# Expert rows gated and scatter-added onto the output, gathered rows turned by transposing transfers

**Trace summary.** The page is one execution under the profiler, slowest core; times in us unless marked ns, Lnnn a source line. Parts: engine busy times, 40 slices in busy tenths (PEclk is TensorE's granted clock), DMA queues, the critical chain, the costliest instruction groups (busy, mean ns, idle before and its releaser), DMA issues.

```text
span 1179.4 us, 25482 instructions
## 1 busy us (share of the span) xinstructions
PE 983.1 (83%) x7915; PEld 722.2 (61%) x7916; DVE 715.9 (61%) x1761; ACT 502.6 (43%) x992; POOL 514.3 (44%) x656
## 2 busy tenths in 40 slices
PE   6966679999999999998762259999999999999920
PEld 5644444555555555555331149989989998998820
DVE  6974346777878877888833833544544554454337
ACT  3522235666667767666641123323323333332300
POOL 5121200144445554555565334556555555555310
PEclk9975687988989989999975569999999999999965
DMA  8000101222322222333324011121222222121139
GB/s 233 1 1 9 36 28 38 74 85 91 98 92 91 91 91 92 99 102 99 110 72 99 0 37 58 60 78 63 74 76 77 66 71 80 62 71 53 36 120 326
DMA packets 86543, 92.64 MB, mean 79 GB/s; under 512 B 18032, under 2 KB 76688, under 8 KB 86352
## 3 DMA queue, kind: packets, MB, share of 16 engines
q1 hardware_dynamic: 76736, 68.78, 18.6%
q0 software_dynamic: 8400, 22.32, 6.2%
q10 hardware_dynamic: 1344, 0.74, 0.2%
HBM read 51.70 MB, written 27.00 MB: 67 GB/s over the span
## 4 chain that ended last, share of the span: by engine, by line
PE 70%; DVE 14%; issue 5%; DMA 3%; POOL 3%; ACT 3%; SPq 1%; DVEq 0%; POOLq 0%; ACTq 0%
PE acc L1968 18%; PE big L1958 17%; PE big L1734 6%; PE acc L1793 5%; DVE work L1250 4%; PE py L1727 3%; PE py L1705 3%; PE acc L1705 2%; PE big L1610 2%; PE px L1675 2%; PE big L1617 2%; PE px L1683 1%; PE py L1805 1%; PE px L1667 1%; DMA expert_w<-in_x 1%
## 5 line engine op out<-in xcount | busy, mean ns | idle before, releaser
L1025 ACT ACTIVATE work<-big,work 128x256 f32<-128x256 f32 x312 | 122.1, 475 | 276.3 <-DVE work L1490 234.8
L1968 PE MATMUL acc<-expert_w,work 128*128 x1872 | 213.7, 275 | 4.9 <-DVE work L1490 4.9
L1958 PE MATMUL big<-work,expert_w 128*128 128x256 f16 x1872 | 214.4, 275 | 2.9 <-ACT work L1018 2.9
L1250 DVE TENSOR_REDUCE work<-big 128x4 f32<-128x1024 f32 x128 | 155.7, 1217 | 89.0 <-PE big L1734 88.9
L1958 PEld LDWEIGHTS big<-work,expert_w 128*128 x1872 | 184.6, 99 | 26.5 <-issue 3.4
L1968 PEld LDWEIGHTS acc<-expert_w,work 128*128 128x128 f16 x1872 | 183.1, 99 | 26.9 <-issue 5.2
L1501 DVE SCALAR_TENSOR_TENSOR work<-acc,work 128x256 f32<-128x256 f32 x78 | 29.5, 419 | 193.1 <-PE acc L1968 193.1
L1734 PE MATMUL big<-work 64*128 64x256 f16 x1024 | 106.6, 296 | 20.1 <-DVE work L1250 15.5
L737 POOL DMA_INDIRECT y_rows<-work,sidx x78 | 87.2, 1117 | 47.3 <-POOL sidx L734 33.7
L1490 DVE TENSOR_TENSOR work<-work 128x1024 bf16<-128x1024 f32 x78 | 101.0, 1295 | 2.7
L730 POOL DMA_INDIRECT work<-m_rows,gidx x78 | 77.2, 989 | 45.0 <-POOL gidx L727 33.2
(11 more groups left out here) (319 smaller groups left out, 1691.7 us busy)
## 6 DMA issues: line engine op xcount, KB each, us to landing
work<-in_L_ffn_W SPq DMA_DIRECT2D x64, 256.0 KB, 2.8
work<-expert_w SPq DMA_DIRECT2D x96, 128.0 KB, 2.1
work<-y_rows SPq DMA_DIRECT2D x32, 256.0 KB, 4.2
h_rows<-expert_w SPq DMA_DIRECT2D x16, 256.0 KB, 2.2
x_rows<-expert_w SPq DMA_DIRECT2D x16, 256.0 KB, 2.5
m_rows<-work SPq DMA_DIRECT2D x16, 256.0 KB, 2.2
mats<-h_rows SPq DMA_DIRECT2D x32, 128.0 KB, 2.2
expert_w<-in_x SPq DMA_DIRECT2D x3, 1024.0 KB, 17.2
```

The source lines that it names most:

```text
L1025: last = s.activation(hf[:, f, :], big[:, half, k * TT:(k + 1) * TT], ACT.Gelu_apprx_tanh, bias=b1e[:, bass.ds(e * FC + f, 1)], scale=1.0 ...
L1250: v.tensor_reduce(mx[:, :, :, u].rearrange("p c r -> p r c"), big[:, 0, :].rearrange("p (r c k) -> p r c k", r=2, c=NS), AX.X, ALU.max, ne ...
L1958: last = t_.matmul(dst, w[:, bass.ds(e * (NC * F) + (c * F + f * P), P)], x[:, c, :], start=(n == 0 and c == 0), stop=(n == 2 and c == NC ...
L1968: last = t_.matmul(acc[:, 2 * t, :], x[:, f, t * P:(t + 1) * P], w[:, bass.ds(e * (FC * D) + f * D, D)], start=(f == 0 and n == 0), stop=( ...
```

**Starting point.**

| what | value |
|---|---|
| time, median of 3 runs (range) | 1184.43 us (1179.39 to 1184.86) |
| the profiled execution: its time, its span | 1181.15 us, 1179.4 us |
| PE busy, share of the span | 983.1 us, 83% |
| DVE busy | 715.9 us, 61% |
| POOL busy | 514.3 us, 44% |
| ACT busy | 502.6 us, 43% |
| chain that ended last, the largest shares | PE 70%, DVE 14%, issue 5%, DMA 3%, POOL 3% |
| granted TensorE clock, mean of the span | 0.872 of full speed |

**Reference program.**

```python
x = x + ctx @ Wo                                   # rows of the attention part
m = layernorm(x)                                   # T = 4096 rows of D = 256
probs = softmax(m @ Wg)                            # E = 8 experts
wts, idx = top_k(probs, 2); wts = wts / sum(wts)
h1 = gelu(m @ W1[e] + b1[e])                       # for each expert e; F = 1024
ye = h1 @ W2[e] + b2[e]
out = h + x + sum_k wts[k] * ye[idx[k]]            # h: the residual around the block
```

**Patch.** A token's two gate weights are now stored behind its row of m (8 bytes more), and come along with each gather. VectorE picks the right one of the two (`rows_in`), and multiplies the slot's rows and bias by it (`rows_out`). The scatter adds the rows onto the output in memory; the rows that only fill up a slot have an index out of bounds, and are dropped. What they are added to has been put there in the image stage: h by a plain store, x by an adding transfer that GpSimd issues. The combine stage, `y_rows`, and the addition of residuals in the expert stage are gone.

The gathered rows are no longer turned by TensorE. SyncE issues two transposing transfers for each slot (`turn`), from the gathered tile `xg` straight into `xT[u]`, of which there are now two; the copies out of PSUM on ScalarE and VectorE are gone.

```diff
-    h2_dram = dram("h2_rows", [T, D], F32)
-    x4_dram = dram("x4_rows", [T, D], F32)
-    m_dram = dram("m_rows", [T, 2 * D], F16)
-    y_dram = dram("y_rows", [2 * T + NSLOT, D], F32)
+    GW = 4
+    m_dram = dram("m_rows", [T, 2 * D + GW], U16)
+    sums = out.rearrange("i s d -> (i s) d")
...
     @block.sync
-            sp.dma_start(img(h2_dram)[i], h2).then_inc(h2_stored.sem, 16)
-        def store_x4(i):
-            x4_ready.wait(sp, i, 1)
-            sp.dma_start(img(x4_dram)[i], slot_of(i)).then_inc(x4_stored.sem, 16)
+            sp.dma_start(img(sums)[i], h2).then_inc(h2_stored.sem, 16)
...
+        sp.wait_ge(r_dve, ROUTE_GATES)
+        sp.dma_start(m_dram.rearrange("(j p) d -> p j d", p=P)[:, :, 2 * D:2 * D + GW], wts[:].bitcast(U16)).then_inc(gates_in, 16)
...
+        def turn(j, u):
+            x_in.wait(sp, j, 2)
+            up_done.wait_before(sp, j - 1, 2, alone=passed_sp)
+            for t in range(2):
+                sp.dma_start_transpose(xT[u][:, :, t * P:(t + 1) * P], xg[:, t, 0:2 * D].bitcast(U16)).then_inc(xT_in.sem, 16)
+            xT_in.wait(sp, j, 2)
+            sp.sem_inc(x_taken.sem, 1)
...
+        turn(0, 0)
+        turn(1, 1)
+        with sp.Fori(0, (NT - 3) // 2) as r:
+            for u in range(2):
+                turn(r * 2 + u + 2, u)
+                rows_stored(r * 2 + u)
+        turn(NT - 1, (NT - 1) % 2)
+        for j in range(NT - 3, NT):
             rows_stored(j)
-        def load_rows(r, k):
...
-        def store_out(r, k, region, first):
...
     @block.gpsimd
+        def add_x4(i):
+            x4_ready.wait(pool, i, 1)
+            h2_stored.wait(pool, i, 1)
+            pool.dma_start(img(sums)[i], slot_of(i), accum_op=ALU.add).then_inc(x4_stored.sem, 16)
...
         def gather(j):
-            xT_psum.wait_before(pool, j, 1)
+            x_taken.wait_before(pool, j, 1)
+            gates_ready.wait_before(pool, j, 1)
...
         def scatter(j):
             y_ready.wait(pool, j, 1)
+            y_free.wait_before(pool, j, 1)
...
-                g.indirect_dma_start(y_dram, bass.IndirectOffsetOnAxis(ap=sidx[:, t:t + 1], axis=0), ys[:, t, :], None).then_inc(y_out.sem, 16)
+                g.indirect_dma_start(sums, bass.IndirectOffsetOnAxis(ap=sidx[:, t:t + 1], axis=0), ys[:, t, :], None,
+                                     bounds_check=T - 1, oob_is_err=False, compute_op=ALU.add).then_inc(y_out.sem, 16)
...
-        def residual(j, region, first):
...
+        x4_stored.wait(pool, B - 1, 1)
+        with pool.Fori(0, NT - 3) as j:
             gather(j + 3)
             scatter(j)
...
     @block.vector
         def rows_in(j):
-            xT_psum.wait(dve, j, 1)
-            up_done.wait_before(dve, j, 2)
-            v.tensor_copy(xT_lo.rearrange("p a b -> p (a b)"), py[:, 0:256].bitcast(BF16)).then_inc(xT_lo_ready.sem, 1)
+            xT_in.wait(dve, j, 2, alone=passed_dve)
+            two = xg[:, :, 2 * D:2 * D + GW].bitcast(F32)
+            v.tensor_tensor(gated, two, chosen[:, bass.ds(j * 4, 4)].rearrange("p (t k) -> p t k", k=2), ALU.mult).then_inc(gate_chain.sem, 1)
+            gate_chain.wait(dve, j, 1)
+            v.tensor_reduce(gates[:, bass.ds(j * 2, 2)], gated, AX.X, ALU.add).then_inc(gates_ready.sem, 1)
 
         def rows_out(j, e):
+            bias = b2e[:, bass.ds(e * D, D)]
+            gates_ready.wait(dve, j, 1)
+            for t in range(2):
+                last = v.tensor_scalar(gbias[:, t, :], bias, gates[:, bass.ds(j * 2 + t, 1)], WS, ALU.mult, ALU.mult)
+            last.then_inc(bias_ready.sem, 1)
+            bias_ready.wait(dve, j, 1)
             down_done.wait(dve, j, 1)
             y_free.wait_before(dve, j, 1)
             for t in range(2):
-                last = v.scalar_tensor_tensor(ys[:, t, :], acc[:, 2 * t, :], 1.0 / WS, b2e[:, bass.ds(e * D, D)], ALU.mult, ALU.add)
+                last = v.scalar_tensor_tensor(ys[:, t, :], acc[:, 2 * t, :], gates[:, bass.ds(j * 2 + t, 1)], gbias[:, t, :], ALU.mult, ALU.add)
             y_ready.sig(last)
...
-        def combine(r, region, first):
...
     @block.tensor
-        def turn(j):
...
-        with pe.Fori(0, NT - 2) as j:
-            up(j + 1, expert(pe, j + 1))
-            turn(j + 2)
+        up(0, expert(pe, 0), 0)
+        with pe.Fori(0, (NT - 3) // 2) as r:
+            for u in range(2):
+                j = r * 2 + u
+                up(j + 1, expert(pe, j + 1), 1 - u)
+                down(j, expert(pe, j))
```

More of the change, by code:

```diff
@@ L22 @@
 U32 = mybir.dt.uint32
+U16 = mybir.dt.uint16
 AX = mybir.AxisListType
@@ L259, in build @@
     mx1, mx2, pick = rt(NTL), rt(NTL), rt(NTL)
-    wts = sb("wts", [P, 2, NTL])
+    wts = sb("wts", [P, NTL, 2])
     pos = rt(2 * NTL)
@@ L285, in build @@
     at[0] = at_fixed + E * D + E * FC
-    xg = v3(wk(512).bitcast(F16), 2)
-    xT_hi = v3(wk(256).bitcast(F16), 2)
-    xT_lo = v3(wk(256).bitcast(BF16), 2)
+    wk(-at[0] % 8)
+    xT = [v3(wk(512).bitcast(U16), 4) for _ in range(2)]
+    xg = v3(wk(2 * D + GW).bitcast(F16), 2)
+    chosen, gates = rt(2 * NCOL), rt(NCOL)
+    gated = v3(rt(4), 2)
+    gbias = v3(rt(512), 2)
+    xT_hi = [t[:, 0:NC, :].bitcast(F16) for t in xT]
+    xT_lo = [t[:, NC:2 * NC, :].bitcast(BF16) for t in xT]
     hf = v3(wk(2048), FC)
@@ L292, in build @@
     ys = v3(wk(512), 2)
[L294 to L300, removed]
     ident_bf = sb("ident_bf", [P, P], BF16)
@@ L366, in build @@
     x_in = Count(sem("x_in"), 2, 16, opened=False)
-    xT_psum, xT_hi_ready, xT_lo_ready = Count(sem("xT_psum"), 1), Count(sem("xT_hi_ready"), 1), Count(sem("xT_lo_ready"), 1)
+    xT_in, x_taken, gates_ready = Count(sem("xT_in"), 2, 16, opened=False), Count(sem("x_taken"), 1), Count(sem("gates_ready"), 1)
     up_done, gelu_done, split_done = Count(sem("up_done"), 2), Count(sem("gelu_done"), 2), Count(sem("split_done"), 2)
@@ L373, in build @@
     src_ready, dst_ready = Count(sem("src_ready"), 1), Count(sem("dst_ready"), 1)
[L375 to L378, removed]
+    gates_in, gate_chain, bias_ready = sem("gates_in"), Count(sem("gate_chain"), 1), Count(sem("bias_ready"), 1)
+    ROUTE_GATES = 18
     ROUTE_MASKS = 15
@@ L449, in store_h2 @@
             h2_ready.wait(sp, i, 1)
-            sp.dma_start(img(h2_dram)[i], h2).then_inc(h2_stored.sem, 16)
-        def store_x4(i):
-            x4_ready.wait(sp, i, 1)
-            sp.dma_start(img(x4_dram)[i], slot_of(i)).then_inc(x4_stored.sem, 16)
+            sp.dma_start(img(sums)[i], h2).then_inc(h2_stored.sem, 16)
         def store_mhl(i):
             mhl_ready.wait(sp, i, 1)
-            sp.dma_start(img(m_dram)[i], mhl).then_inc(mhl_stored.sem, 16)
+            sp.dma_start(img(m_dram)[i][:, :, 0:2 * D], mhl.bitcast(U16)).then_inc(mhl_stored.sem, 16)
         def load_weights(c, n):
@@ L505, in image_round @@
                 store_mhl(c2)
-            if is_image(c1):
-                store_x4(c1)
             if is_image(n2):
@@ L515, in _ @@
             image_round(i)
-        for c in (*c_in, y_free, res_in):
-            c.open(sp)
+        y_free.open(sp)
         sp.wait_ge(img_done_pe, 1)
@@ L524, in _ @@
                      allow_slow_non_contiguous=True).then_inc(r_ld, 16)
-        for c in (h2_stored, x4_stored, mhl_stored):
+        sp.wait_ge(r_dve, ROUTE_GATES)
+        sp.dma_start(m_dram.rearrange("(j p) d -> p j d", p=P)[:, :, 2 * D:2 * D + GW], wts[:].bitcast(U16)).then_inc(gates_in, 16)
+        for c in (h2_stored, mhl_stored):
             c.wait(sp, B - 1, 1)
[L527 to L533, removed]
+        x_taken.open(sp)
+        def turn(j, u):
[5 more added lines that the diff above has]
+            sp.sem_inc(x_taken.sem, 1)
         def rows_stored(j):
@@ L537, in rows_stored @@
             sp.sem_inc(y_free.sem, 1)
-        with sp.Fori(0, NRA) as j:
-            load_residual(j, res_a, 0)
-            rows_stored(j)
[L543 to L550, removed]
-        def load_rows(r, k):
-            for n in range(2):
-                sp.dma_start(yb[k][n], yv[n][r * CK + k]).then_inc(c_in[k].sem, 16)
-        def store_out(r, k, region, first):
[L557 to L569, removed]
+        turn(0, 0)
[6 more added lines that the diff above has]
+        for j in range(NT - 3, NT):
+            rows_stored(j)
     @block.gpsimd
@@ L702, in image_round @@
                 weights(i - 2, 3, w2hi, w2lo)
+            if is_image(i - 1):
+                add_x4(i - 1)
             if is_image(i + 5):
@@ L729, in gather @@
             for t in range(2):
-                g.indirect_dma_start(xg[:, t, :], None, m_dram, bass.IndirectOffsetOnAxis(ap=gidx[:, t:t + 1], axis=0)).then_inc(x_in.sem, 16)
+                g.indirect_dma_start(xg[:, t, :].bitcast(U16), None, m_dram, bass.IndirectOffsetOnAxis(ap=gidx[:, t:t + 1], axis=0)).then_inc(x_in.sem, 16)
         def scatter(j):
             y_ready.wait(pool, j, 1)
+            y_free.wait_before(pool, j, 1)
```

(75 more changed lines are left out.)

**Forecast.** The prediction took a once-per-slot loop through SyncE, VectorE and GpSimd, 14.6 us, to bound the expert stage: 38 x 14.6 = 555 us plus 730 us outside the slots makes 1285 us, range 1200 to 1400 us.

**Effect.** Change in run time: +13.7%.

The changed kernel takes 1344.8 us (median of 4 runs, 1339.0 to 1346.7), the kernel before 1181.9 us (median of 4, 1177.98 to 1184.86). The ratio is 1.137, with a 95% interval of 1.132 to 1.143: it is slower by 163 us.

What follows compares the result with a forecast made beforehand.

Steps and rivals of the forecast that it cites:

- TensorE sets the pace before, 10.92 us per slot: Expert stage before the change: TensorE takes 5.24 us for up, 5.24 for down, 0.44 for identity products per slot.
- The ring of SyncE, VectorE and GpSimd: Expert stage: the three engines wait on each other in a loop, once per slot, making TensorE wait in each slot.
- Its length, 14.6 us: Expert stage, per slot: gates 0.5, gather 3.3, scatter 5.3, addition 1 and turn 4.5 us take 14.6 us.
- the scatter with its addition: Expert stage, per slot: scatter 5.3 us from the old kernel's end, plus a guessed 1 us for adding in memory.
- The turn, 4.5 us (3 to 8 possible): Expert stage, per slot: two transposing transfers, one behind the other, estimated against 2.1 us for a plain 128 KB move.
- Gates 0.5 us, gather 3.3 us: Expert stage, per slot: 0.5 us guessed for two tiny gate operations, 3.3 us for the gather, from 888.51 to 891.81.
- Everything outside the slots, 730 us: Whole kernel except 38 slots: 769 us before, less 39 us saved by removing the combine stage.
- The tail: Kernel's end behind the last slot: the combine stage's 46 us shrink to the last scatter, about 7 us.
- Cost of the residual's adding transfer in the image stage: none: Image stage: storing the residual as an adding transfer should cost nothing visible.
- The forecast's other side, about 1130 us: Expert stage: turns land like plain moves, additions are free, gather overlaps turn; loop under 10.48 us; chance of faster 0.1.

**Why the prediction was right, and which terms were off.**

The forecast was 1285 us, and 1344.8 us were measured. The main cause of the slowdown, shown by a run: SyncE waits for a slot's scattered rows to land before it issues the turn of a later slot, and VectorE's and GpSimd's orders hang the next scatter on that turn. This closes a ring that goes round once per slot (one round is a lap below), in 16.48 us where TensorE needed 10.92. With that one wait moved from SyncE to GpSimd, and nothing else of the change touched, the kernel took 1161.9 us instead of 1344.8, and a lap 11.54 us. Other cures, such as a GpSimd that scatters before it gathers, weren't run.

Point by point:

- *TensorE sets the pace before, 10.92 us per slot.* Right. With the identity products put back beside the adding scatters, the slot took 10.93 us.
- *The ring of SyncE, VectorE and GpSimd.* Right, in all its members: the chain over a slot goes turn, gates, gather, scatter, landing, turn, and TensorE's products are not in it.
- *Its length, 14.6 us.* Too short by 1.9 us, which over 38 slots is 71 us; the 11 us by which everything else was set too high stand against it, and leave the miss of 60. The step that failed is the scatter with its addition, forecast at 6.3 us (5.3 from the old plain scatter, 1 guessed for the addition). In one lap read from the chain it took 8.1 us, and 7.9 us in the mean, which is what the other terms leave of the mean lap (16.48 less 3.8, 0.9, 3.6 and 0.3). With the addition left out (1278.8 us in all) the lap fell by 1.8 us, so the guess of 1 us was low by 0.8. The other 0.8 is that I took the plain one, 5.3 us, from the quiet end of the kernel: without the addition it took 6.1 us in the mean of the loop. There VectorE works beside it. 37 of the 78 index instructions of the changed kernel began while VectorE subtracted (the split of the gelu's result, 1.22 us each) and took 1.78 to 2.40 us; the others took 1.54 to 1.61 us. One started late instead (1.88 us idle, not 0.9), just as a subtraction ended. The Trainium skill ("DMA: Bandwidth & Descriptors", section "SWDGE vs HWDGE vs iDMA") says that VectorE, in its 2-port mode, locks GpSimd out of the memory in which GpSimd writes its descriptors. The trace agrees in so far as the long ones fall together with work of VectorE; it doesn't show the mode, and VectorE's casts (0.69 us each) met only two of the 78, which took 1.78 and 1.80 us and met a subtraction as well. No run here took VectorE's work away, so the cause of the longer ones is not shown.
- *The turn, 4.5 us (3 to 8 possible).* It took 3.8, and with plain copies in its place the lap fell by only 0.8 us (1314.6 us in all). The Trainium skill ("Advanced Engine Details and Errata", section "X-Bar Transpose (TRN2)") calls such transfers as fast as regular ones; for the landing the trace agrees (2.5 us against 2.3), for the issue it doesn't (1.2 us each against 0.6).
- *Gates 0.5 us, gather 3.3 us, no term for SyncE's own step.* 0.9, 3.6 and 0.3: another microsecond, since hand-overs between engines cost some tenths, which I had left out: 0.25 us from the turn's landing to VectorE's first operation, 0.33 from the scatter's landing to the next issue. It cancels against the turn's 0.7.
- *Everything outside the slots, 730 us.* 1344.8 - 38 x 16.48 = 719. The tail was right to two microseconds (8.7 against 7), and the removal of the combine stage is worth 40 us, where I had 39: with the turn given back to TensorE the kernel takes 1138.8 us, against 1178.4 of the kernel before in the same round of measurements. The 11 us are mostly those of the first two laps, which take 10.5 us each in the mean (693.56 to 714.60 us): the ring isn't closed before the first scatter.
- *Cost of the residual's adding transfer in the image stage: none.* The first up products start at 693.6 us, and did at 693.5 before the change. In the four other runs, which have the same image stage, they start between 687.3 and 693.5 us, so a cost of a few microseconds would not show.

The forecast's other side, about 1130 us, had the ring falling under TensorE's pace (10.48 us). Not even without the addition (14.68 us per lap) or with plain copies for turns (15.72 us) does it. With the ring opened the time comes close, but a second ring of turn, gates and gather holds the slot at 11.54 us. So the transposing transfers don't save TensorE's 0.44 us per slot there either; they cost 0.6 (1161.9 us in all, against 1138.8 with the identity products).

TensorE's granted clock fell from 0.98 to 0.86 in the expert stage. In some slots it was at the lower of its two levels, 1.2 GHz, for a while after TensorE had stood idle: 0.50 from 1012.5 to 1016.5 us, 1.00 from 1018.5 us, so that the up products of this slot took 7.6 us instead of 5.4. The changed kernel's timeline (start us, us, idle before), and its windows with the granted clock behind the busy times:

```profile
1012.49 7.63 PE L1895 MATMUL big<-work,expert_w 128*128 128x256 f16 x48 [4.25 <-DMA work<-work]
```

```profile
1012.50:1014.50 2.00, 2.00 (x10) 1.48 (x11) 0.97 (x5) 0.00 (x0) 0.41 (x2) 0.50 0.00 0
...
1018.50:1020.00 1.50, 1.50 (x16) 1.34 (x15) 0.57 (x1) 0.80 (x3) 0.87 (x1) 1.00 0.10 22
```

The lower clock is a consequence. The chain doesn't contain these products, and in the run with the ring opened the clock was at 0.98 again.

**What to carry to other kernels.**

A queue that issues transfers and also waits for others' results takes part in the order of the loop. List, for each wait of such a queue, which later issue stands behind it, and follow the edges through all engines until they come back; the length of that ring, divided by the slots it spans, is a floor of the loop, whatever each engine's busy share. Where a page names a transfer as what an engine waited for, compare the transfer's own landing time with the wait before calling it slow: here it was 2.5 us of a lap of 16.5, and the cure was to let another engine do the waiting. And two halves of one change should be priced apart: one was worth 40 us, and the other cost 206 us on top of it, or 23 us with the ring opened.

**What the runs showed that was not expected.**

- A transposing transfer costs SyncE 1.2 us to issue (1.19 to 1.31), a plain copy of the same tile 0.6 us.
- It lands later with scatters beside it: 2.5 us when no scatter is in flight, 3.4 us in the median (2.6 to 3.7) when the turn overlaps the adding scatter of another slot.
- An index instruction on GpSimd takes up to 0.8 us longer when it begins during a subtraction of VectorE's (128x1024 elements, 1.22 us): 2.4 us instead of 1.6.
- An adding scatter of 128 rows of 1 KB holds GpSimd for 1.54 us at the least, a plain one with the same bounds check for 0.97 us.
- Not shown here is whether one slot's scatters have to land before the next slot's begin, since no run let those of two slots overlap. Two slots can hold the same token, and the Trainium skill ("DMA: Bandwidth & Descriptors", section "Rules for kernel authors") states that an accumulating transfer reads its destination and writes it later, with nothing that guards it in between.
